# Attention on one core: weighted sums of two key tiles in one block every other step, a third buffer of probabilities, and the matrix unit's tasks laid out anew

## What was changed

There are now three buffers of probabilities, used in turn over the steps of all sequences. The product with the values is done at even steps only, for the two steps before, one right behind the other; at odd steps there is none. ScalarE waits for the product of three steps back, and no more for that of two steps back. The list of tasks is in another order and at other steps: the projections that take most matmuls are at odd steps, `out0` and `out1` are at steps 9 and 13, `v0` and `v1` at 11 and 15, and `k0` comes ahead of `q0`. Statistics of the layer norm and one inversion of the sums are at other steps too. A scratch area for descriptors is set to 2,048 bytes.

```diff
--- before.py
+++ after.py
@@ -92,6 +92,7 @@
         rope_c, rope_s = trig, sb("rope_s", [PART, S])
         r_hi, r_lo = sb("r_hi", [PART, S], f32r), sb("r_lo", [PART, S], f32r)
         rope_rows = sb("rope_rows", [3 * HD, 2, S], f32r)[:, :, :]
+        probs_c = sb("probs_c", [P, J, S])
         v_new = sb("v_new", [P, TT, D])
         maxima = [sb(f"maxima{i}", [P, TT, J]) for i in range(2)]
         neg_max = sb("neg_max", [J, S], f32r)
@@ -120,9 +121,12 @@
 
 
 
-        *stack, probs, parts, v_ones = layer(
-            *((f"stack{g}", [P, J, 2, S], f32r) for g in range(NG)), ("probs", [P, 2, J, S], f32),
+        *stack, probs_ab, parts, v_ones = layer(
+            *((f"stack{g}", [P, J, 2, S], f32r) for g in range(NG)), ("probs_ab", [P, 2, J, S], f32),
             ("parts", [P, DT, 4, S], f32r), ("v_ones", [P, TT, HEADS, HD, 2], f32))
+
+
+        probs_of = lambda n, s: (probs_ab[:, 0, :, :], probs_ab[:, 1, :, :], probs_c[:, :, :])[(STEPS * n + s) % 3]
 
 
         w2_raw, w2_mix, w3_hi, w3_lo, w1_hi, w1_lo, w2_hi, w2_lo, hid_hi, w1_raw, w3_raw, silu_sb, hid = layer(
@@ -184,11 +188,11 @@
 
         TASKS = [
             (0, "hT0", "ln"), (1, "hT1", "ln"), (2, "maxT1", "cur"), (3, "kvrope", "nxt"),
-            (4, "q0", "nxt"), (5, "k0", "nxt"), (6, "maxT2", "cur"), (7, "v0", "nxt"), (7, "fw0", "ffn"),
-            (8, "q1", "nxt"), (8, "fw1", "ffn"), (9, "k1", "nxt"), (9, "fw2", "ffn"), (10, "maxT3", "cur"),
-            (11, "out0", "prev"), (12, "out1", "prev"), (13, "v1", "nxt"), (13, "fw3", "ffn"),
-            (14, "maxT0", "nxt"),
+            (4, "k0", "nxt"), (5, "q0", "nxt"), (6, "maxT2", "cur"), (7, "q1", "nxt"), (7, "fw0", "ffn"),
+            (8, "k1", "nxt"), (9, "out0", "prev"), (10, "maxT3", "cur"), (11, "v0", "nxt"), (11, "fw1", "ffn"),
+            (12, "fw2", "ffn"), (13, "out1", "prev"), (14, "maxT0", "nxt"), (14, "fw3", "ffn"), (15, "v1", "nxt"),
         ]
+        QK_ORDER = ["k0", "q0", "q1", "k1"]
         FIRST, SECOND = ("ln", "nxt"), ("cur", "ln", "nxt")
         MIDDLE, LAST = ("prev", "cur", "ln", "nxt"), ("prev", "cur", "ln", "ffn")
 
@@ -223,7 +227,7 @@
             if name[:2] == "fw":
                 return [(fw_scaled, i + 1)]
             if name[0] in "qk":
-                return [(lo_done, 4 * n + (2 * i + (name[0] == "k") + 1))]
+                return [(lo_done, 4 * n + (QK_ORDER.index(name) + 1))]
             kind, each = {"hT": (h_ready, DT), "v": (v_evac, 2), "out": (y_gated_done, 2), "maxT": (neg_ready, NG)}[name[:-1]]
             return [(kind, each * n + i + 1)]
 
@@ -295,7 +299,7 @@
         transpose_at = lambda first_body: HT - 1 if first_body else 4
         TAIL_OUT_AT = HT - 2
 
-        NORMALISE_AT = [(7, 0), (7, 2), (8, 0), (8, 2), (11, 0)]
+        NORMALISE_AT = [(6, 0), (6, 2), (8, 0), (8, 2), (10, 0)]
 
         block = ctx.enter_context(nc.Block())
 
@@ -503,7 +507,7 @@
                 for j in range(J):
                     last = nc.tensor.matmul(ps[2 * HD * j:2 * HD * (j + 1), PVB, :],
                                             v_ones[:, pt, J * pg + j, :, :].rearrange("p d o -> p (d o)"),
-                                            probs[:, s % 2, j, :], start=pt == 0, stop=pt == TT - 1)
+                                            probs_of(b, s)[:, j, :], start=pt == 0, stop=pt == TT - 1)
                 last.then_inc(pv_done, 1)
 
             def task(k, name):
@@ -564,7 +568,7 @@
                     if k.kinds == FIRST and s == 3:
                         pe.wait_ge(w_hi_done, 2)
                         pe.wait_ge(w_lo_done, 2)
-                    if k.kinds == FIRST and s == 4:
+                    if k.kinds == FIRST and s == 5:
                         pe.wait_ge(wq_lo_done, 1)
                     if k.kinds == FIRST and s == 6:
                         later_modulation()
@@ -596,9 +600,11 @@
                         if (j, tile) == (2, score_tile):
                             for name in k.at(s):
                                 task(k, name)
-                            if s > 0 and k.cur:
+                            if s > 0 and s % 2 == 0 and k.cur:
+                                prob_v(k.b, s - 2)
                                 prob_v(k.b, s - 1)
                             if s == 0 and k.prev:
+                                prob_v(k.b - 1, STEPS - 2)
                                 prob_v(k.b - 1, STEPS - 1)
                         if ahead if tile is max_tile else k.cur:
                             tile(j)
@@ -623,6 +629,7 @@
                                  for w, h in terms_of((w_hi, w_lo), (h_hi, h_lo)) for kt in range(DT)]
                         product(ps[:, bank + m % 2, :], pairs, len(pairs)).then_inc(full, 1)
                         if first_body and m == 0 and bank == GB:
+                            prob_v(B - 1, STEPS - 2)
                             prob_v(B - 1, STEPS - 1)
                     if first_body and m == TAIL_OUT_AT:
                         pe.wait_ge(attn_lo_done, DT * B)
@@ -710,8 +717,8 @@
             def exponentials(k, s, j):
                 wait(act, sc_full, TILES * k.b + J * s + j + 1)
                 if j == 0:
-                    wait(act, pv_done, STEPS * k.b + s - 1)
-                nc.scalar.activation(probs[:, s % 2, j, :], ps[:, SCB + sc_turn[J * s + j], :], ACT.Exp, scale=SCALE).then_inc(exp_done, 1)
+                    wait(act, pv_done, STEPS * k.b + s - 2)
+                nc.scalar.activation(probs_of(k.b, s)[:, j, :], ps[:, SCB + sc_turn[J * s + j], :], ACT.Exp, scale=SCALE).then_inc(exp_done, 1)
 
             def read_task(k, name):
                 bank = MISC
@@ -893,7 +900,7 @@
                             layer_norm(k.b + 2, *k.normalised, t)
                         if (s, j) == (2, 0) and k.prev:
                             invert_sums(k.b - 1, 1)
-                        if (s, j) == (11, 2) and k.cur:
+                        if (s, j) == (10, 2) and k.cur:
                             invert_sums(k.b, 0)
                     if k.ffn and s in (10, 11):
                         if s == 10:
@@ -934,7 +941,7 @@
                         wait(dve, h_lo_done, DT * (k.b + 2))
                     gate_attn(k.b - 1, n, bank)
                 elif name[0] in "qk":
-                    order = 2 * n + (name[0] == "k")
+                    order = QK_ORDER.index(name)
                     hi, lo = (parts[:, n, i, :] for i in ((Q_HI, Q_LO) if name[0] == "q" else (K_HI, K_LO)))
                     wait(dve, stack_loaded[2 * n + 1], LOADED * (k.b + 1))
                     wait(dve, hi_done, 4 * (k.b + 1) + order + 1)
@@ -1172,7 +1179,7 @@
         "trig_in": np.concatenate([cos, cos, sin, sin]),
         "hada_in": hada,
     }
-    nc = bacc.Bacc("TRN2", target_bir_lowering=False, num_devices=1)
+    nc = bacc.Bacc("TRN2", target_bir_lowering=False, num_devices=1, dynamic_dma_scratch_size=2048)
     arrays, args = {}, []
     for name, a in data.items():
         a = np.ascontiguousarray(a)
```

## The program it belongs to

```python
h = _layernorm(x, axis=-1) * (1 + ca) + sa
...
scores = jnp.einsum('bqhd,bkhd->bhqk', q, k) * scale
attn = jax.nn.softmax(scores, axis=-1)
out = jnp.einsum('bhqk,bkhd->bqhd', attn, v_c).reshape(b, s, HEADS * HEAD_DIM)
return out @ w_out
...
x = x + ga * _L0_attn_ref(h, ...)
h = _layernorm(x, axis=-1) * (1 + cb) + sb
x = x + gb * _L0_ffn_ref(h, ...)
```

## The kernel as it stood

| | before |
|---|---|
| the profiled execution's own time | 845.96 us |
| its span in the profile | 844.2 us |
| TensorE busy | 798.4 us, 95% |
| VectorE busy | 523.8 us, 62% |
| ScalarE busy | 456.0 us, 54% |
| mean granted TensorE clock | 0.984 |
| 300 to 355 us: PE, DVE, ACT busy | 54.77, 42.84, 42.13 us of 55 |
| one exponential (L714), of 512 | 608 ns |

### Profiler output for the unedited kernel

How to read it: one execution, slowest core, us unless ns; L and a number is a source line. 1 busy time by engine, 2 the same in 40 slices (tenths; PEclk the granted TensorE clock), 3 DMA queues, 4 the chain that set the end, 5 groups by cost and what they waited for, 6 DMA issues and landing times.

```text
span 844.2 us, 12423 instructions
## 1 busy us (share of the span) xinstructions
PE 798.4 (95%) x4324; PEld 546.5 (65%) x4324; DVE 523.8 (62%) x923; ACT 456.0 (54%) x853; POOL 405.7 (48%) x306
## 2 busy tenths in 40 slices
PE   2678999999999999999999999998999999999997
PEld 2435545565565565655655654468898988989887
DVE  2586877877878877877877776575434344253332
ACT  2216777767767677677677586663224242342321
POOL 7673456366475475575575571435413324224211
PEclk9969999999999999999999999999999999999999
DMA  5296474554654644654644647000101001011010
GB/s 179 34 148 132 72 86 64 90 68 71 90 61 73 90 57 80 86 69 79 84 71 75 85 69 190 28 21 13 32 1 31 31 0 31 0 31 31 0 32 26
DMA packets 40529, 52.99 MB, mean 63 GB/s; under 512 B 12360, under 2 KB 23880, under 8 KB 40480
## 3 DMA queue, kind: packets, MB, share of 16 engines
q1 hardware_dynamic: 40224, 52.11, 36.4%
q10 hardware_dynamic: 256, 0.26, 0.2%
HBM read 16.39 MB, written 4.47 MB: 25 GB/s over the span
## 4 chain that ended last, share of the span: by engine, by line
PE 80%; DMA 7%; ACT 6%; DVE 3%; POOL 2%; issue 2%; ACTq 0%; POOLq 0%; DVEq 0%
PE ps L478 29%; PE ps L590 14%; PE ps L504 12%; PE ps L582 11%; PE ps L650 11%; DMA stack<-neg_max 7%; ACT probs L714 3%; PE ps L484 1%; POOL stack L1032 1%; PE ps L541 1%; ACT h_hi L673 1%; ACT neg_max L745 1%; ACT h_raw L668 1%; DVE maxima L916 1%; ACT pv_sb L678 0%
## 5 line engine op out<-in xcount | busy, mean ns | idle before, releaser
L916 DVE TENSOR_REDUCE maxima<-ps 128x1 f32<-128x512 f32 x512 | 319.8, 681 | 91.0 <-PE ps L582 90.6
L714 ACT ACTIVATE probs<-ps 128x512 f32<-128x512 f32 x512 | 273.4, 608 | 119.4 <-PE ps L590 119.1
L590 PE MATMUL ps<-stack 113*128 113x512 f32 x512 | 217.9, 429 | 10.3 <-DMA stack<-neg_max 9.2
L582 PE MATMUL ps<-stack 112*128 112x512 f32 x512 | 208.2, 412 | 1.7 <-DVE maxima L916 1.0
L590 PEld LDWEIGHTS ps<-stack 113*128 113x128 f32 x512 | 96.8, 190 | 144.6 <-ACT probs L714 63.6
L504 PE MATMUL ps<-probs,v_ones 128*32 128x512 f32 x1024 | 137.2, 608 | 0.0
L764 ACT ACTIVATE silu_sb<-ps 128x512 f32<-128x512 f32 x64 | 38.2, 597 | 165.6 <-PE ps L478 165.6
L1041 POOL CAST stack<-rope_rows 48x4096 fp32r<-48x4096 f32 x32 | 115.4, 3617 | 10.0 <-DMA rope_rows<-r_hi 10.0
L582 PEld LDWEIGHTS ps<-stack 112*128 112x128 f32 x512 | 99.4, 195 | 24.7 <-DVE maxima L916 7.4
L957 DVE TENSOR_TENSOR hid<-ps,silu_sb 128x512 f32<-128x512 f32 x64 | 44.2, 690 | 93.4 <-PE ps L478 86.8
L1012 POOL TENSOR_TENSOR h_lo<-h_raw,h_hi 128x512 fp32r<-128x512 f32 x32 | 40.8, 1284 | 93.7 <-ACT h_hi L673 93.4
(11 more groups left out here) (109 smaller groups left out, 1018.9 us busy)
## 6 DMA issues: line engine op xcount, KB each, us to landing
stack<-parts SPq DMA_DIRECT2D x96, 256.0 KB, 7.6
x<-x_in SPq DMA_DIRECT2D x8, 512.0 KB, 12.7
attn<-pv_sb SPq DMA_DIRECT2D x32, 128.0 KB
inv<-inv_dram SPq DMA_DIRECT2D x16, 256.0 KB
out<-x SPq DMA_DIRECT2D x7, 512.0 KB, 3.1
gate_now<-gates_dram SPq DMA_DIRECT2D x16, 128.0 KB, 4.2
wmod_sb<-wmod SPq DMA_DIRECT2D x1, 1024.0 KB, 10.0
rope_rows<-r_hi SPq DMA_DIRECT2D x32, 32.0 KB, 2.0
```

The costliest lines, as they stand in the source:

```text
L582: nc.tensor.matmul(ps[:, MAXB + max_turn[at], :], stack[mg][0:MROW, j, 0, qt * P:(qt + 1) * P], stack[mg][0:MROW, j, 1, :], start=True, st ...
L590: nc.tensor.matmul(ps[:, SCB + sc_turn[at], :], stack[g][0:MROW + 1, j, 1, kt * P:(kt + 1) * P], stack[g][0:MROW + 1, j, 0, :], start=True ...
L714: nc.scalar.activation(probs[:, s % 2, j, :], ps[:, SCB + sc_turn[J * s + j], :], ACT.Exp, scale=SCALE).then_inc(exp_done, 1)
L916: nc.vector.tensor_reduce(out=maxima[mg % 2][:, qt, j:j + 1], in_=ps[:, MAXB + max_turn[at], :], axis=AX.X, op=ALU.max).then_inc(max_free, 1)
```

## Timing with the edit

Change in run time: +1.1%.

The changed kernel takes 855.95 us (median; 855.39 to 856.89), the kernel before 846.94 us in the same set of runs: a ratio of 1.0107 (95% interval 1.008 to 1.0134). The forecast was 835 us, and its range ended at 844.

What follows compares the result with a forecast made beforehand. TensorE was taken as the limit in the attention part. Fewer visits were to save 13 to 19 us, VectorE's idling to cost some 6 us, and later deadlines for the rows of maxima to return 1 to 3 us: 835 us, 826 to 844.

Steps and rivals of the forecast that it cites:

- TensorE sets the pace: Attention part: TensorE is the limit, busy 54.77 of 55 us, so shortening its own sequence shortens the run.
- a pair saves 0.2 to 0.3 us: TensorE's visits to the product with the values: halving them saves 13 to 19 us over 8 blocks of 8 pairs.
- the price of waiting: Around steps 6 to 9: VectorE idles, then must catch up; 0.5 to 1 us a block, some 6 us in all.
- 1 us more to arrive: Rows of maxima: they get 1 us more to arrive at most places, worth 1 to 3 us.
- The forecast's way to be slower: VectorE falls behind in most pairs; TensorE waits 0.4 us more in each than visits save: 860 us; chance of slower 0.08.

## Afterwards

### Why the prediction was wrong

The main cause of the measured 9 us: with the product with the values done in pairs, TensorE has none at odd steps, runs on to its score tiles there and is then stopped by what the other chains still owe it. A stall is time beyond the usual 0.235 us between two neighbouring tiles. Per sequence the stalls rose by 3.5 us, from 0.73 to 4.22 us, while the pairs saved 1.9 us; the period went from 61.63 to 63.21 us. Of the 3.5 us, 1.35 are waits for the row of maxima at steps 4 and 12 (once at 8), 1.17 waits for VectorE at steps 6 and 8, 0.58 waits for ScalarE at step 2, and 0.4 have no releaser in the trace. That the pairs bring the waits for VectorE and ScalarE is shown: with the new list and a product at every step there is almost none (0.2 us) from 70 to 520 us. Of the 1.35 us for the row, 0.85 us come with the new list alone.

**Right: TensorE sets the pace, and a pair saves 0.2 to 0.3 us.** Two products in one visit lie 0.88 us apart, and the way in and out, 0.1 us each, is paid once. Measured over whole sequences the eight pairs saved 1.9 us, 0.24 us each. Over eight sequences that is 15 us, within the 13 to 19 us of this term.

**Wrong: the price of waiting, put at 0.5 to 1 us per sequence for VectorE alone; all stalls together grew by 3.5 us.** The estimate set VectorE's work for two steps (5.45 us of maxima and 1 to 2 us of others) against TensorE's time for two steps, and found them near even at steps 6 to 9. VectorE's own part, 1.17 us, came out a little above that and at about the place named. But it is so small only because the row of maxima stops TensorE first: without the wait for the row, the stalls for VectorE were 2.78 us per sequence. The waits for ScalarE (0.58 us) were put at nothing, without a reason. And a balance of this kind counts work and leaves out where VectorE stands still. This is VectorE's timeline of the changed kernel at an odd step (start, duration, line, operation, count, and in brackets the idle time ahead and its releaser):

```profile
343.06 0.69 DVE L948 TENSOR_TENSOR parts<-ps,parts 128x512 fp32r<-128x512 f32 x1 [1.05 <-ACT parts L743]
343.67 1.28 DVE L923 TENSOR_REDUCE maxima<-ps 128x1 f32<-128x512 f32 x2
```

and TensorE's of the same stretch:

```profile
341.66 0.62 PE L482 MATMUL ps<-h_lo,wq_hi 128*128 128x512 f32 x2
342.12 0.40 PE L594 MATMUL ps<-stack 113*128 113x512 f32 x1
...
343.54 0.47 PE L594 MATMUL ps<-stack 113*128 113x512 f32 x1
344.41 0.51 PE L586 MATMUL ps<-stack 112*128 112x512 f32 x1 [0.39 <-DVE maxima L923]
```

VectorE waits 1.05 us until ScalarE has rounded the projection, subtracts for 0.69 us, and only then comes to a maximum that has lain ready. TensorE writes tiles from 342.12 us on, fills the three banks and is held until 344.41 us. In the kernel before, the same handoff looked like this (three engines in one view):

```profile
344.36 1.06 PE L504 MATMUL ps<-probs,v_ones 128*32 128x512 f32 x8
344.40 0.41 DVE L793 BATCH_NORM_STATS2 stats<-x 128x6 f32<-128x256 f32 x1
344.52 0.58 ACT L736 CAST parts<-ps 128x512 fp32r<-128x512 f32 x1 [1.03 <-PE ps L478]
345.21 0.69 DVE L941 TENSOR_TENSOR parts<-ps,parts 128x512 fp32r<-128x512 f32 x1 [0.40 <-ACT parts L736]
345.36 0.50 PE L590 MATMUL ps<-stack 113*128 113x512 f32 x1
```

There the product with the values kept TensorE from the score tiles from 344.36 to 345.36 us, while ScalarE rounded the projection and until VectorE had begun to subtract (345.21 us). The runs point to order more than pace. With each maximum taken over half of the columns (421 in place of 682 ns) the ratio to the kernel before fell only from 1.0107 to 1.0064, and 0.74 us of stalls stayed at steps 6 and 8. With all of VectorE's work kept, and only its reading of the task's product moved behind the fourth maximum at odd steps, TensorE's 6.4 us of waits for the maxima vanished, and the ratio was 1.0056. The two ratios can't be told apart; what differs is that the second leaves no wait for VectorE's maxima. The Trainium skill, "TensorE: Matmul & The Clock Gate", section "Architectural detail: the array is 16× 32×32, not 1× 128×128", says that VectorE's and ScalarE's queues are strictly first in, first out; by that rule a ready maximum can't pass a waiting subtraction, and the 1.05 us of idle time above agree.

**Wrong: the rows of maxima do not get 1 us more to arrive, but less.** The forecast gave the rows of maxima 1 us more, about the length of one product, and 1 to 3 us of time back for it. That holds only if the second product is new time between the transposes at step 2 and the first score tile of step 4. But the product of step 3, which lay there too, has moved into the pair: there were two products in between before and after, and now they are shorter by the visit saved. From the transposes of the maxima at step 2 to where TensorE could begin the score tiles of step 4 there were 7.05 us before (319.31 to 326.36) and 6.69 us after (327.07 to 333.76), while the row was there only after 7.44 and 7.86 us. In three other sequences the time to the deadline was again 7.04 to 7.07 and 6.71 to 6.72 us, and the row took 7.68 to 8.04 us before and 7.89 to 8.26 us after; why it took longer isn't shown. Stalls behind this wait rose from 0.68 to 2.03 us per sequence. The new list has a large part in this (with it alone they were 1.53 us). Taking the wait away altogether brought the ratio from 1.0107 to 1.0051, not more, because TensorE then ran into VectorE instead: those waits rose from 6.4 to 14.5 us.

**Pairs or new list?** Not the list. The list with a product at every step took 849.2 us, a ratio of 1.0014 that can't be told from no change, and it had the third buffer and the smaller scratch area too; the pairs with the old list took 869.7 us, 1.0254. The new list softens the loss, probably because it takes the long projections off the steps that hold a pair; this reason was not tested.

**How the loss is held together.** Several limits lie close behind one another. With no wait for the rows and with only half the columns in each maximum and each exponential, the two kernels came level (839.3 and 840.7 us), with 2.0 us of stalls per sequence left in the one with pairs; VectorE's later reading on top brought it to 833.3 us with none, and made it 0.9% faster than the relieved kernel without pairs. So the saving of the pairs is real, and in these runs it came out only where nothing else was late. The forecast's way to be slower (VectorE falls behind in most pairs, and TensorE waits 0.4 us more in each than the visits save, 860 us) was right in kind: measured were 0.44 us of added stalls per pair (3.5 us over eight) against 0.24 us saved, so 0.2 us net. But VectorE held TensorE in two pairs of eight only, and is a third of the sum. The forecast gave this way a chance of 0.08.

**Left open.** ScalarE's share (0.58 us of stalls per sequence, early in step 2, behind a copy, a rounding and a modulation that stand among the exponentials in its queue) was never taken away alone, and 0.45 us of stalls per sequence have no releaser in the trace.

### What to carry to other kernels

Before merging two short visits of the busiest engine, list what happens on the other engines while each visit lasts: a visit that looks like overhead may be the cover for a handoff (here 1.9 us of visits were saved and 3.5 us of stalls came). For each place that loses its visit, add up the handoff in queue order (wait, then reading, then the first piece of work that frees a buffer) and set it against the buffers' depth, not against the average pace of the engine. And count what lies between a producer and its deadline on both sides of the move; time that is put in at one place was taken out at another.

### What the runs showed of the hardware that was not expected

- Of two products with the values back to back, the second begins 0.88 us after the first, and the next tile 0.97 us after that: 1.85 us in place of twice 0.99 us. Going in costs about 0.1 us once more (0.33 us between starts, where two score tiles lie 0.235 us apart), and coming out as much (0.34 us).
- A maximum over 256 columns took 421 ns against 682 ns over 512: by an estimate from these two, about 1 ns a column and 160 ns that do not shrink. Cutting the columns by half cut this instruction by 38% only.
- An engine at half load can be the one that holds the busiest: in the kernel with pairs, without the waits for the rows and with half the columns in each maximum and exponential, VectorE was busy for 57% of the time from 70 to 520 us (255.86 of 450 us), and TensorE still waited 11.2 us for it there.
